# Self-attention scores with 64-row tiles: sixteen matmuls of 128 columns instead of thirty-two of 64

## The chip, the cores and the metric

The kernel runs on one core of one Trainium2 chip. The metric is the device time of one execution in microseconds (us); the time of a kernel is the median of its runs. The engines are named as the profile names them: PE is the matrix engine (TensorE), with its weight loads shown apart as PEld, DVE is VectorE, ACT is ScalarE, POOL is GpSimd, and SP is SyncE, which only issues transfers here.

## What is computed

One decoder layer in float32 on an input of 32 x 64 rows of 256 numbers: self-attention, cross-attention on a compressed key/value context, and a ternary feed-forward layer, each with a layer norm and a residual. The change is in the self-attention, which works along the first axis (32 positions, causal) for each of 64 sequences, with 16 heads of 16 numbers:

```python
qkv = jnp.einsum('lne,fe->lnf', x, weight_qkv)
q, k, v = jnp.split(qkv, 3, axis=-1)
q = q.reshape(l, n, h, dh) * jnp.asarray(SCALE, x.dtype)
k = k.reshape(l, n, h, dh)
v = v.reshape(l, n, h, dh)
attn = jnp.einsum('lnhd,mnhd->nhlm', q, k)
causal = jnp.tril(jnp.ones((l, l), dtype=bool))
attn = jnp.where(causal, attn, jnp.asarray(-jnp.inf, attn.dtype))
attn = jax.nn.softmax(attn, axis=-1)
out = jnp.einsum('nhlm,mnhd->lnhd', attn, v).reshape(l, n, e)
return jnp.einsum('lne,fe->lnf', out, weight_out)
```

## The kernel before

The work is cut into 16 tiles of 128 rows. In the first part of the program (up to about 117 us of the trace) every tile t holds four whole sequences of 32 positions, and the self-attention runs over the tiles; the second part is cross-attention and feed-forward over 16 tiles again and is not touched.

The order is written out by hand. Each engine has a function `step_a(i, p)` that is called for i = -2 to 19, and each handles several tiles in one step, so that the work is pipelined. Semaphores named `a_...` count finished tiles. In step i the engines do this, in this order:

- PE: scores of tile i (`scores_a`, L810), queries and keys of tile i + 1 (L775), values of tile i + 1 (L791), weighing of the values of tile i - 1 (`weigh_a`, L826), output projection of tile i - 2 (L837), transposes of tile i + 2 (L767).
- ACT: copies the queries of tile i + 1 out of PSUM (`qt`, L564), spreads the keys of tile i + 1 (`kx`, L578), takes the exponentials of tile i (`pe`, L559), copies the even heads' result of tile i - 1 (`ot_even`, L553), then the values of tile i + 1 (`vs`, L569) and the transposed input of tile i + 2 (`xt`, L547).
- DVE: adds the mask to the scores of tile i (`sm`, L1172), row maxima (L1178), the 32 x 32 transposes of tile i - 1 (L1191), standardises tile i + 2, residual, statistics of tile i + 3, sums of the exponentials of tile i (`rs`, L1182), merges the heads of tile i - 1 (`ot`, L1204), reciprocals (L1186). Steps 1 to 3 have some preparation of feed-forward weights behind that (`setup_a`).
- POOL: subtracts the maxima (`sd`, L292) and multiplies by the reciprocals (`pn`, L299).
- SP: loads the input of a later tile, stores a finished one, and loads in steps 5 to 14 one 512 KB block of weights or context per step.

A head has only 16 numbers, and the smallest block of rows that PE can address apart is 32. So two heads share a block of 32 rows, and ACT writes the keys twice, into `kx[..., j, :]` for j = 0 and 1, each time scaled by a column of the table `parity` that is 1 on the rows of one head and 0 on those of the other. One matmul then takes 32 rows of `qt` (stationary) against 64 columns of `kx` (the two copies) and gives the scores of two heads of one sequence. There are 4 row blocks, 4 sequences and 2 groups of 128 rows: 32 matmuls per tile. In float32 each becomes two weight loads and two matmul records, so the trace shows 64 of each. The row block r sets the PSUM bank of `quad`, the sequence n its 32 partitions.

The scores of tile i wait for four things: queries and keys of tile i, the mask of tile i - 1, and, since `quad` is also where the weighing of the values writes, the merge of the heads of tile i - 2 (`need(eng, a_o, t - 1)`), which DVE does in step i - 1. Below, S0 to S15 are the times at which the scores of tiles 0 to 15 start.

Of the kernel before, what the change touches and what calls it, by code (L numbers as in the profile page):

```python
# [7 lines left out]
P = 128  # L8
E = 256
KT = E // P  # L10
NT = 16
L, N = 32, 64
H = 16
DH = 16
# [4 lines left out]
HP = H // 2  # L19
# [10 lines left out]
ALU = mybir.AluOpType  # L30
ACT = mybir.ActivationFunctionType
# [6 lines left out]
def need(eng, sem, count):  # L38

    if count > 0:  # L40
        eng.wait_ge(sem, count)
# [25 lines left out]
def upto(t):  # L67

    return min(t, NT)
# [14 lines left out]
def decoder_layer(nc, x, ctx_t, seg, w_qkv_t, w_out_t, w_kvc, w_kvc_t, w_dq, w_uq_t, w_qr,  # L84
                  w_uk_t, w_kr, w_uv_t, w_o, w_ff, b_ff, ident_c, causal_c, parity_c,
                  cos_c, sin_c, sin_q_c, kidx_c, x1_dram, out):
    with ExitStack() as ctx:
        def sb(name, shape, dt=F32):
            return ctx.enter_context(nc.sbuf_tensor(name, shape, dt))

        def sem(name):
            return ctx.enter_context(nc.semaphore(name))

        bank = [ctx.enter_context(nc.psum_tensor(f"bank{i}", [P, 512], F32)) for i in range(4)]
        quad = ctx.enter_context(nc.psum_tensor("quad", [P, 4, 512], F32))
# [6 lines left out]
        table_loaded = sb("table_loaded", [P, 1])  # L102
        ln_eps = sb("ln_eps", [P, 1])
        causal = sb("causal", [P, L])
        parity = sb("parity", [P, 2])
        cos_t = sb("cos_t", [P, N])
        sin_t = sb("sin_t", [P, N])
        sin_q = sb("sin_q", [P, N])
# [44 lines left out]
        xh = sb("xh", [P, 2, E])  # L153
        xt = sb("xt", [P, 2, KT, P])
        qt = sb("qt", [P, 2, 2, P])
        kx = sb("kx", [P, 2, 2, 2, P])
        vs = sb("vs", [P, 2, E])
        sm = sb("sm", [P, 2, 1024])
        sd = sb("sd", [P, 2, 1024])
# [5 lines left out]
        pt = sb("pt", [P, 2, 1024])  # L165
# [15 lines left out]

        kvn = sb("kvn", [P, NT, BPT, KVC])
        qct = sb("qct", [QC, 2, P])
        ctxo = sb("ctxo", [P, 2, HP, P])
        x2, x2b, h3 = late[:, 0, :, :], late[:, 1, :, :], late[:, 2, :, :]
        stat3 = sb("stat3", [P, 2, 6])
        mv3 = sb("mv3", [P, 2, 2])
# [36 lines left out]
        a_s_ps, a_masked, a_max, a_diff, a_exp, a_sum, a_rec, a_norm, a_pt = (sem(s) for s in (  # L224
            "a_s_ps", "a_masked", "a_max", "a_diff", "a_exp", "a_sum", "a_rec", "a_norm", "a_pt"))
# [34 lines left out]
        a_kp = bank[2][:, 0:E].rearrange("p (f t) -> p f t", f=KT)  # L260
# [16 lines left out]
        rows = (slice(0, 64), slice(64, P))  # L277
# [258 lines left out]
        def _(eng):  # L536
# [34 lines left out]
            def keys(t, p):  # L571
                eng.wait_ge(a_k_ps, t + 1)
                need(eng, a_s_ps, t - 1)
                if t == 0:
                    eng.wait_ge(in_masks, 32)

                for j in range(2):
                    final = eng.activation(kx[:, p, :, j, :], a_kp, ACT.Copy, scale=parity[:, j:j + 1])  # L578
                final.then_inc(a_k, 1)

            def step_a(i, p):
                if live(i + 1):
                    queries(i + 1, 1 - p)
                    keys(i + 1, 1 - p)
                if live(i):
                    exps(i, p, L, SELF_SCALE, a_diff, a_norm, a_exp)
                if i >= NT - 1:
                    products_out(i, 0)
                if live(i - 1):
                    even_heads_out(i - 1, 1 - p)  # L590
                if live(i + 1):
                    values(i + 1, 1 - p)
                if live(i + 2):
                    x_t(i + 2, p, a_xt_ps, a_v_ps, a_xt, a_t)
                if i == 1:
                    eng.wait_ge(in_ident, 16)
                    eng.activation(ident_b[:, :], ident[:, :], ACT.Copy).then_inc(ident_b_made, 1)
                if i >= NT - 1:
                    products_out(i, 1)
                if i == NT + 1:  # L600
                    for g in range(3):
                        keys_out(g)
# [159 lines left out]
        def _(eng):  # L762
# [36 lines left out]
            def scores_a(t, p):  # L799
                eng.wait_ge(a_q, t + 1)  # L800
                eng.wait_ge(a_k, t + 1)


                need(eng, a_masked, t)
                need(eng, a_o, t - 1)
                eng.sem_inc(pe_begun, 1)
                for g in range(2):
                    for n in range(NPT):
                        for r in range(4):
                            final = eng.matmul(quad[32 * n:32 * n + 32, r, g * 64:g * 64 + 64],  # L810
                                              qt[32 * r:32 * r + 32, p, g, 32 * n:32 * n + 32],
                                              kx[32 * r:32 * r + 32, p, g, :, 32 * n:32 * n + 32],
                                              start=True, stop=True)
                final.then_inc(a_s_ps, 1)

            def weigh_a(t, p):

                eng.wait_ge(a_masked, upto(t + 2))
                eng.wait_ge(a_v, t + 1)
                eng.wait_ge(a_pt, t + 1)  # L820
                eng.sem_inc(pe_begun, 1)
                ptv = pt[:, p, 0:512].rearrange("p (r g c) -> p r g c", r=4, g=2)
                for g in range(2):
                    for r in range(4):
                        for n in range(NPT):
                            final = eng.matmul(quad[32 * r:32 * r + 32, n, g * 64:g * 64 + 64],  # L826
                                              vs[32 * n:32 * n + 32, p, 32 * (4 * g + r):32 * (4 * g + r) + 32],
                                              ptv[32 * n:32 * n + 32, r, g, :], start=True, stop=True)
                final.then_inc(a_o_ps, 1)

            def project_a(t, p):
# [71 lines left out]
            def step_a(i, p):  # L903
                if live(i):
                    scores_a(i, p)
                if live(i + 1):
                    queries_a(i + 1, 1 - p)
                    keys_a(i + 1, 1 - p)
                    values_a(i + 1, 1 - p)
                last_steps = i >= NT - 1  # L910
                if last_steps and live(i - 2):
                    project_a(i - 2, p)
                if last_steps:
                    make_products(i, 0)
                if live(i - 1):
                    weigh_a(i - 1, 1 - p)
                if live(i - 2) and not last_steps:
                    project_a(i - 2, p)
                if live(i + 2):

                    need(eng, a_q, i + 2)
                    transpose_x(i + 2, p, a_xh, a_xt, i + 2, a_t, a_xt_ps)
                if last_steps:
                    make_products(i, 1)
                if i == NT + 1:
                    for g in range(NG):
                        keys(g)
                    key_rows(0)
# [195 lines left out]
        def _(eng):  # L1124
# [42 lines left out]
            def mask_a(t, p):  # L1167
                if t == 0:
                    eng.wait_ge(in_masks, 32)
                eng.wait_ge(a_s_ps, t + 1)  # L1170
                need(eng, a_diff, t - 1)
                eng.tensor_tensor(sm[:, p, 0:512].rearrange("p (r g m) -> p r g m", r=4, g=4),  # L1172
                                  quad[:, :, 0:P].rearrange("p r (g m) -> p r g m", g=4),
                                  causal[:, None, None, :].to_broadcast([P, 4, 4, L]), ALU.add).then_inc(a_masked, 1)

            def row_max(t, p, width, masked, done, half=None):
                eng.wait_ge(masked, t + 1 + (half == 1))
# [212 lines left out]
def shape_constants():  # L1390

    half = R // 2
    inv_freq = (np.float32(1.0) / np.power(np.float32(10000.0), np.arange(half, dtype=np.float32) / np.float32(half))).astype(np.float32)
    ang = (np.arange(N, dtype=np.float32)[:, None] * inv_freq).astype(np.float32)
    cos, sin = np.cos(ang).T, np.sin(ang).T
    row = np.arange(P)
    return {
        "ident_c": np.eye(P, dtype=np.float32),
        "causal_c": np.where(np.arange(L)[None, :] <= (row % L)[:, None], 0.0, NEG).astype(np.float32),
        "parity_c": ((row // DH % 2)[:, None] == np.arange(2)[None, :]).astype(np.float32),  # L1400
        "cos_c": np.concatenate([cos, cos, cos, cos]).astype(np.float32),
        "sin_c": np.concatenate([-sin, sin, -sin, sin]).astype(np.float32),
        "sin_q_c": np.concatenate([sin, -sin, sin, -sin]).astype(np.float32),
        "kidx_c": np.tile(np.arange(N, dtype=np.float32) + LOOKBACK // 2, (P, 1)),
    }
# [36 lines left out]
```

## Time and profile before

| | us |
|---|---|
| median of 3 runs | 358.84 (358.6 to 359.12) |
| the profiled execution | 356.51 |
| its span in the trace | 354.6 |
| self-attention part, first scores (S0) | 12.60 |
| S5, S6, S15 | 41.68, 47.59, 106.12 |

The times in the trace run from the start of the span. The profiled execution is 1.9 us longer than its span, and 2.3 us shorter than the median of the other runs. A row of the timeline merges instructions of one line that follow each other closely; a bracket says how long the engine sat idle before and what released it, and "issue" stands for an idle time that no semaphore in the profile explains.

### The profile page before, as it was taken

Reading aid. Unit: us, or ns where it says so; the run is one execution under the profiler, and the core shown is the slowest. Engines: PE = TensorE matmul, PEld = TensorE weight load, DVE = VectorE, ACT = ScalarE, POOL = GpSimd, SP = SyncE. Lnnn points to the kernel's source line nnn. Section 1 sums busy time; section 2 is a strip of 40 time slices with the busy share of each in tenths; the row PEclk is TensorE's granted clock in tenths of the full one; section 3 lists DMA queues with packets and bytes.
Section 4 is the critical chain, followed back from the end, with each engine's and each line's share of the span. In section 5 each row is a group of like instructions: output and inputs, shape, how many; then the busy total and the mean of one; then the engine's idle time right before and its main releaser. Section 6 shows DMA issues by size and latency. Waiting matters only on the chain.

```text
span 354.6 us, 14288 instructions
## 1 busy us (share of the span) xinstructions
PE 322.7 (91%) x5988; PEld 273.5 (77%) x5988; DVE 278.3 (78%) x581; ACT 161.5 (46%) x359; POOL 173.9 (49%) x224
## 2 busy tenths in 40 slices
PE   8988998889899986799999999999999999998771
PEld 8777877767777555789888988988898898887550
DVE  1599876777775444889999999989998999997854
ACT  1554353344353665343364356336436534633341
POOL 1354444344425077255556566555655755464532
PEclk9999999999999999989999999999999999999896
DMA  4440633533431115451232133023213302321000
GB/s 129 135 104 10 187 110 108 162 95 113 144 93 33 59 46 118 106 138 39 54 91 61 35 91 92 21 72 91 61 35 91 82 18 71 76 53 27 16 18 30
DMA packets 21809, 27.61 MB, mean 78 GB/s; under 512 B 7473, under 2 KB 17265, under 8 KB 21745
## 3 DMA queue, kind: packets, MB, share of 16 engines
q1 hardware_dynamic: 21312, 26.61, 28.5%
q8 instruction: 48, 0.79, 1.0%
q14 instruction: 17, 0.13, 0.1%
q10 hardware_dynamic: 432, 0.08, 0.1%
HBM read 12.53 MB, written 4.19 MB: 47 GB/s over the span
## 4 chain that ended last, share of the span: by engine, by line
PE 74%; issue 9%; DVE 6%; DMA 5%; POOL 3%; ACT 2%; SPq 0%; POOLq 0%; DVEq 0%; ACTq 0%
PE bank L953 16%; PE bank L1031 16%; PE quad L974 10%; PE bank L775 6%; PE quad L988 4%; PE quad L1004 4%; DMA xall<-x 3%; PE bank L940 3%; PE quad L810 2%; PE bank L791 2%; PE quad L826 2%; PE bank L837 2%; PE bank L767 2%; POOL sd L292 1%; PE quad L875 1%
## 5 line engine op out<-in xcount | busy, mean ns | idle before, releaser
L299 POOL TENSOR_TENSOR pn<-pe,ri 128x512 f32<-128x512 f32 (+1 forms) x32 | 46.4, 1449 | 57.3 <-DVE ri L1186 57.3
L292 POOL TENSOR_TENSOR sd<-sm,mx 128x512 f32<-128x512 f32 (+1 forms) x32 | 46.4, 1450 | 47.5 <-DVE mx L1178 47.5
L1031 PE MATMUL bank<-wvo,ctxo 128*128 128x256 f32 x256 | 62.7, 393 | 1.9 <-ACT ctxo L658 1.6
L1031 PEld LDWEIGHTS bank<-wvo,ctxo 128*128 128x128 f32 x256 | 47.3, 194 | 8.4 <-ACT ctxo L658 2.3
L974 PE MATMUL quad<-kall,qq 64*64 64x64 f32 x2048 | 35.4, 225 | 5.5 <-issue 5.5
L974 PEld LDWEIGHTS quad<-kall,qq 64*64 64x64 f32 x2048 | 33.0, 140 | 7.7 <-issue 6.1
L679 ACT ACTIVATE hsq<-late 128x256 f32<-128x256 f32 x16 | 6.7, 418 | 66.7 <-DVE late L1165 66.7
L775 PE MATMUL bank<-xt,wqkv 128*128 128x128 f32 x256 | 32.8, 281 | 1.5 <-issue 0.9
L953 PE MATMUL bank<-qct,wq_latent 96*128 96x128 f32 x256 | 34.0, 276 | 0.0
L1182 DVE TENSOR_REDUCE rs<-pe 128x16 f32<-128x512 f32 (+2 forms) x33 | 30.2, 915 | 4.1 <-ACT pe L559 3.8
L775 PEld LDWEIGHTS bank<-xt,wqkv 128*128 128x128 f32 x256 | 29.8, 191 | 3.2 <-ACT xt L547 1.0
L953 PEld LDWEIGHTS bank<-qct,wq_latent 96*128 96x128 f32 x256 | 31.1, 192 | 0.8 <-issue 0.8
L1178 DVE TENSOR_REDUCE mx<-sm 128x16 f32<-128x512 f32 (+2 forms) x33 | 30.7, 929 | 1.1
L953 PE MATMUL bank<-qct,wq_rope 96*128 96x128 f32 x256 | 31.5, 276 | 0.0
L559 ACT ACTIVATE pe<-sd 128x512 f32<-128x512 f32 (+1 forms) x33 | 27.1, 820 | 7.9 <-POOL sd L292 7.7
L953 PEld LDWEIGHTS bank<-qct,wq_rope 96*128 96x128 f32 x256 | 30.0, 192 | 0.6 <-issue 0.4
L450 POOL TENSOR_TENSOR ve<-mv,ln_eps 128x1 f32<-128x1 f32 x48 | 10.6, 220 | 39.8 <-DVE mv L1160 39.6
L452 POOL TENSOR_TENSOR rstd<-ve,neg_half 128x1 f32<-128x1 f32 x48 | 27.0, 562 | 3.8
L1272 DVE TENSOR_TENSOR qq<-bank,cos_t 128x512 f32<-128x512 f32 x32 | 22.0, 686 | 3.7 <-PE bank L953 3.7
L648 ACT ACTIVATE pt<-quad 128x512 f32<-128x512 f32 x32 | 17.4, 594 | 14.3 <-PE quad L988 14.2
L1278 DVE TENSOR_TENSOR qq<-qq,q_sw 128x1024 f32<-128x1024 f32 x16 | 20.6, 1287 | 3.8 <-DMA q_sw<-q_sin 3.8
L674 ACT ACTIVATE qq<-bank 128x512 f32<-128x512 f32 x32 | 19.2, 601 | 6.2 <-PE bank L953 6.1
(125 smaller groups left out, 613.9 us busy)
## 6 DMA issues: line engine op xcount, KB each, us to landing
q_sw<-q_sin SPq DMA_DIRECT2D x64, 128.0 KB, 2.3
xall<-x SPq DMA_DIRECT2D x16, 128.0 KB
x_dram<-x SPq DMA_DIRECT2D x16, 128.0 KB
qq<-w_o SPq DMA_DIRECT2D x4, 512.0 KB, 5.2
xall<-x_dram SPq DMA_DIRECT2D x16, 128.0 KB, 2.3
out<-res SPq DMA_DIRECT2D x16, 128.0 KB, 2.1
kall<-kall SPq DMA_DIRECT2D x8, 128.0 KB, 2.3
wqkv<-w_qkv_t SPq DMA_DIRECT2D x3, 256.0 KB, 5.4
```

Of the source, the lines that this page charges most:

```text
L292: eng.tensor_tensor(heads_in(sd, p, width, half), heads_in(sm, p, width, half), mx[:, p, some, None].to_broadcast([P, some.stop - some.sta ...
L299: eng.tensor_tensor(heads_in(pn, p, width, half), heads_in(pe, p, width, half), ri[:, p, some, None].to_broadcast([P, some.stop - some.sta ...
L452: eng.tensor_tensor(rt[:, p, :], vet[:, p, :], neg_half[:, :], ALU.pow).then_inc(done, 1)
L559: eng.activation(heads_in(pe, p, width, half), heads_in(sd, p, width, half), ACT.Exp, scale=scale).then_inc(done, 1)
L775: final = eng.matmul(dst[:, f, :], wqkv[:, k, (f0 + f) * P:(f0 + f + 1) * P], xt[:, p, k, :], start=k == 0, stop=k == KT - 1)
L953: final = eng.matmul(bank[g][:, h * P:(h + 1) * P], w[:, 4 * g + h, :], qct[:, p, :], start=True, stop=True)
L974: final = eng.matmul(quad[64 * b:64 * b + 64, 2 + s, N * h:N * h + N], qq[rows[s], p, part, h, 64 * b:64 * b + 64], kall[rows[s], s ^ part ...
L1031: final = eng.matmul(b_y, ctxo[:, p, h, :], wvo[:, h, :], start=h == 0, stop=h == HP - 1)
L1178: eng.tensor_reduce(mx[:, p, half_heads(half)], heads_in(sm, p, width, half), AX.X, ALU.max).then_inc(done, 1)
L1182: eng.tensor_reduce(rs[:, p, half_heads(half)], heads_in(pe, p, width, half), AX.X, ALU.add).then_inc(done, 1)
L1272: final = eng.tensor_tensor(dst.rearrange("p h (b q) -> p (h b) q", b=BPT), src, table[:, None, :].to_broadcast([P, HP, N]), ALU.mult)
L1278: eng.tensor_tensor(qq[:, p, 1, :, :], qq[:, p, 1, :, :], q_sw[:, :, :], ALU.add).then_inc(b_q_rot, 1)
```

## The change

Four heads are handled in one matmul instead of two. ACT writes the keys four times, each copy scaled by a column of a wider table `parity` (now 6 columns: the two of before, which the even and odd heads' results still use, and four that pick one head out of four). The matmul takes 64 rows of `qt` against 128 columns of `kx` (four copies of 32 positions): 2 row blocks, 4 sequences, 2 groups, so 16 matmuls per tile and 32 weight loads with 32 matmul records. The scores now lie in two PSUM banks with 256 columns each instead of four with 128, and the mask instruction and the operand of the weighing matmuls follow that layout with as many elements and instructions as before. `kx` doubles, and `ctxo` (results of the cross-attention) takes the same memory later on.

```diff
-        kx = sb("kx", [P, 2, 2, 2, P])
+        kx = sb("kx", [P, 2, 2, 4, P])
...
-        ctxo = sb("ctxo", [P, 2, HP, P])
+        ctxo = kx[:, :, :, :, :].rearrange("p a g j t -> p a (g j) t")
...
-                for j in range(2):
-                    final = eng.activation(kx[:, p, :, j, :], a_kp, ACT.Copy, scale=parity[:, j:j + 1])
+                for j in range(4):
+                    final = eng.activation(kx[:, p, :, j, :], a_kp, ACT.Copy, scale=parity[:, 2 + j:3 + j])
                 final.then_inc(a_k, 1)
...
                 for g in range(2):
                     for n in range(NPT):
-                        for r in range(4):
-                            final = eng.matmul(quad[32 * n:32 * n + 32, r, g * 64:g * 64 + 64],
-                                              qt[32 * r:32 * r + 32, p, g, 32 * n:32 * n + 32],
-                                              kx[32 * r:32 * r + 32, p, g, :, 32 * n:32 * n + 32],
+                        for u in range(2):
+                            final = eng.matmul(quad[32 * n:32 * n + 32, u, g * P:g * P + P],
+                                              qt[rows[u], p, g, 32 * n:32 * n + 32],
+                                              kx[rows[u], p, g, :, 32 * n:32 * n + 32],
                                               start=True, stop=True)
...
-                ptv = pt[:, p, 0:512].rearrange("p (r g c) -> p r g c", r=4, g=2)
+                ptv = pt[:, p, 0:512].rearrange("p (u g v c) -> p u v g c", u=2, g=2, v=2)
...
-                                              ptv[32 * n:32 * n + 32, r, g, :], start=True, stop=True)
+                                              ptv[32 * n:32 * n + 32, r // 2, r % 2, g, :], start=True, stop=True)
...
-                eng.tensor_tensor(sm[:, p, 0:512].rearrange("p (r g m) -> p r g m", r=4, g=4),
-                                  quad[:, :, 0:P].rearrange("p r (g m) -> p r g m", g=4),
-                                  causal[:, None, None, :].to_broadcast([P, 4, 4, L]), ALU.add).then_inc(a_masked, 1)
+                eng.tensor_tensor(sm[:, p, 0:512].rearrange("p (u h m) -> p u h m", u=2, h=HP),
+                                  quad[:, 0:2, 0:E].rearrange("p u (h m) -> p u h m", h=HP),
+                                  causal[:, None, None, :].to_broadcast([P, 2, HP, L]), ALU.add).then_inc(a_masked, 1)
```

On ACT, one step of the self-attention of before: the queries, the two copies of the keys, then the exponentials and the even heads' result.

```order
L564 ACTIVATE qt<-bank1 128x256 [waits a_s_ps,a_q_ps]
L578 ACTIVATE kx<-bank2,parity 128x2x128 [waits a_s_ps,a_k_ps]
L578 ACTIVATE kx<-bank2,parity 128x2x128
L559 ACTIVATE pe<-sd 128x512 [waits a_norm,a_diff]
L553 ACTIVATE ot_even<-quad,parity 128x4x2x32 [waits a_o,a_o_ps]
```

The same place after the change (the lines are numbered two higher).

```order
L566 ACTIVATE qt<-bank1 128x256 [waits a_s_ps,a_q_ps]
L580 ACTIVATE kx<-bank2,parity 128x2x128 [waits a_s_ps,a_k_ps]
L580 ACTIVATE kx<-bank2,parity 128x2x128 x3
L561 ACTIVATE pe<-sd 128x512 [waits a_norm,a_diff]
L555 ACTIVATE ot_even<-quad,parity 128x4x2x32 [waits a_o,a_o_ps]
```

Nothing changes places; two more copies stand ahead of the exponentials, which work on another tile.

On PE, one step of before, from the scores to the projection.

```order
L810 MATMUL quad<-kx,qt 32x64 [waits a_o,a_masked,a_q,a_k]
L810 MATMUL quad<-kx,qt 32x64 x31
L775 MATMUL bank1<-xt,wqkv 128x128 [waits a_q,a_xt]
L775 MATMUL bank1<-xt,wqkv 128x128 x3
L775 MATMUL bank2<-xt,wqkv 128x128 [waits a_k]
L775 MATMUL bank2<-xt,wqkv 128x128 x3
```

And after the change.

```order
L813 MATMUL quad<-kx,qt 32x128 [waits a_o,a_masked,a_q,a_k]
L813 MATMUL quad<-kx,qt 32x128 x15
L777 MATMUL bank1<-xt,wqkv 128x128 [waits a_q,a_xt]
L777 MATMUL bank1<-xt,wqkv 128x128 x3
L777 MATMUL bank2<-xt,wqkv 128x128 [waits a_k]
L777 MATMUL bank2<-xt,wqkv 128x128 x3
```

The waits and the order are the same; 16 matmuls of twice the columns stand where 32 were.

## Rows read from the trace of the kernel before

**Rows 1.** The page's first part: busy time, share of the span and instructions
```profile
PE 322.7 (91%) x5988; PEld 273.5 (77%) x5988; DVE 278.3 (78%) x581; ACT 161.5 (46%) x359; POOL 173.9 (49%) x224
```

**Rows 2.** The page's DMA queues: packets, MB, share; this queue carries instructions
```profile
q8 instruction: 48, 0.79, 1.0%
```

**Rows 3.** Timeline of step 11: start, length, engine, line, names, count, idle before
```profile
80.71 0.61 DVE L1204 SCALAR_TENSOR_TENSOR ot<-quad,parity,ot_even 128x128 f32<-128x128 f32 x2 [0.26 <-ACT ot_even L553]
...
81.54 0.71 PEld L810 LDWEIGHTS quad<-kx,qt 32*32 32x32 f32 x64 [0.51 <-issue]
...
82.34 1.86 PEld L775 LDWEIGHTS bank<-xt,wqkv 128*128 128x128 f32 x16
...
84.12 0.73 PEld L791 LDWEIGHTS bank<-wqkv,xt 128*128 128x128 f32 x4
...
84.44 0.84 ACT L578 ACTIVATE kx<-bank,parity 128x256 f32<-128x256 f32 x2 [0.51 <-PE bank L775]
...
85.16 0.63 ACT L559 ACTIVATE pe<-sd 128x512 f32<-128x512 f32 x1
...
86.05 0.65 DVE L1182 TENSOR_REDUCE rs<-pe 128x16 f32<-128x512 f32 x1
86.08 0.47 ACT L553 ACTIVATE ot_even<-quad,parity 128x256 f32<-128x256 f32 x1 [0.29 <-PE quad L826]
...
86.62 0.60 DVE L1204 SCALAR_TENSOR_TENSOR ot<-quad,parity,ot_even 128x128 f32<-128x128 f32 x2
...
87.44 0.71 PEld L810 LDWEIGHTS quad<-kx,qt 32*32 32x32 f32 x64 [0.36 <-issue]
```

**Rows 4.** Timeline of weight loads in the cross-attention: a section of 64 x 64 tiles
```profile
205.15 0.65 PEld L1004 LDWEIGHTS quad<-pt,kvn 64*64 64x64 f32 x16
206.19 0.46 PEld L940 LDWEIGHTS bank<-xt,wdq 128*96 128x96 f32 x4 [0.39 <-issue]
```

**Rows 5.** Timeline of the first steps: keys of tile 0, tile 2's way, S2, S3
```profile
11.62 0.84 ACT L578 ACTIVATE kx<-bank,parity 128x256 f32<-128x256 f32 x2 [0.51 <-PE bank L775]
...
17.04 0.38 ACT L547 ACTIVATE xt<-bank 128x256 f32<-128x256 f32 x1
17.46 1.86 PEld L775 LDWEIGHTS bank<-xt,wqkv 128*128 128x128 f32 x16 [0.32 <-ACT xt L547]
...
22.55 0.71 PEld L810 LDWEIGHTS quad<-kx,qt 32*32 32x32 f32 x64 [1.25 <-issue]
...
28.43 0.71 PEld L810 LDWEIGHTS quad<-kx,qt 32*32 32x32 f32 x64 [0.34 <-issue]
...
31.69 1.05 POOL L292 TENSOR_TENSOR sd<-sm,mx 128x512 f32<-128x512 f32 x1 [2.20 <-DVE mx L1178]
```

**Rows 6.** Timeline of PE's weight loads from S5 to step 10, mostly behind pauses
```profile
41.68 0.71 PEld L810 LDWEIGHTS quad<-kx,qt 32*32 32x32 f32 x64 [0.93 <-issue]
...
47.59 0.63 PEld L810 LDWEIGHTS quad<-kx,qt 32*32 32x32 f32 x55 [0.36 <-issue]
...
48.70 0.16 PEld L810 LDWEIGHTS quad<-kx,qt 32*32 32x32 f32 x9 [0.48 <-issue]
...
54.08 0.24 PEld L810 LDWEIGHTS quad<-kx,qt 32*32 32x32 f32 x25 [0.39 <-issue]
...
55.09 0.48 PEld L810 LDWEIGHTS quad<-kx,qt 32*32 32x32 f32 x39 [0.77 <-issue]
...
65.98 0.23 PEld L826 LDWEIGHTS quad<-pt,vs 32*32 32x32 f32 x26 [1.08 <-issue]
...
72.40 0.61 PEld L826 LDWEIGHTS quad<-pt,vs 32*32 32x32 f32 x55 [0.74 <-issue]
...
76.29 1.86 PEld L775 LDWEIGHTS bank<-xt,wqkv 128*128 128x128 f32 x16 [1.02 <-issue]
```

**Rows 7.** Timeline of the last scores (S15) and the mask behind them
```profile
106.12 0.58 PEld L810 LDWEIGHTS quad<-kx,qt 32*32 32x32 f32 x48 [0.72 <-issue]
...
107.41 0.69 DVE L1172 TENSOR_TENSOR sm<-quad,causal 128x512 f32<-128x512 f32 x1 [1.08 <-PE quad L810]
```

More of the change, by code:

```diff
@@ L104, in decoder_layer @@
         causal = sb("causal", [P, L])
-        parity = sb("parity", [P, 2])
+        parity = sb("parity", [P, 6])
         cos_t = sb("cos_t", [P, N])
@@ L1399, in shape_constants @@
         "causal_c": np.where(np.arange(L)[None, :] <= (row % L)[:, None], 0.0, NEG).astype(np.float32),
-        "parity_c": ((row // DH % 2)[:, None] == np.arange(2)[None, :]).astype(np.float32),
+        "parity_c": np.concatenate([(row // DH % 2)[:, None] == np.arange(2)[None, :],
+                                    (row // DH % 4)[:, None] == np.arange(4)[None, :]], 1).astype(np.float32),
         "cos_c": np.concatenate([cos, cos, cos, cos]).astype(np.float32),
```

## The prediction

> **What bounds the kernel now.** I read the page's busy times first: PE is busy 91% of the span, ACT 46% [rows 1]. That average says nothing of the stage that changes, so I took the timeline of one step of the self-attention that has no unexplained pause, step 11 [rows 3]. The reader is to see there which event lets the next scores start. The merge of the heads ends at 86.62 + 0.60 = 87.22 and the scores start at 87.44, 0.22 later; one step earlier it is 81.32 and 81.54. So each step hangs on the merge, and the step is 5.90 us long. Two chains reach the merge almost together: the sums on DVE (86.05, back to back with the work ahead of them), and the `ot_even` copy on ACT, released by PE's weighing at 86.08 and done at 86.55. PE therefore counts in full: what its sections ahead of the weighing lose or gain, `ot_even` feels. The exponentials (85.16 to 85.79) have 0.26 us to spare ahead of the sums.
>
> Then I looked for pauses that no semaphore explains [rows 6]. The scores of S6 stop after 55 of 64 pairs and resume at 48.70, those of S7 stop after 25 and resume at 55.09. A step has 64 + 16 + 4 + 64 + 4 + 2 = 154 pairs of weight load and matmul, so the stops are 154 - 55 + 25 = 124 pairs or 248 instructions apart. The instruction queue moved 48 blocks for 2 x 5988 such records, 249.5 each [rows 1, 2]: PE pauses where the next block of its program has not arrived. Between resumptions lie 6.39 us (48.70 to 55.09), 6.42 (65.98 to 72.40) and 3.89 (72.40 to 76.29), so a block is ready some 3.9 to 6.4 us after PE entered the one before. The nine steps from S6 to S15 took 106.12 - 47.59 = 58.53 us [rows 6, 7], 5.4 more than nine times 5.90.
>
> **Part 1: the scores section, called X.** It takes 82.34 - 81.54 = 0.80 us for 64 pairs now [rows 3]. No row shows a 64 x 32 tile, so I bound it. In the cross-attention 16 pairs on 64 x 64 tiles with 256 columns take 206.19 - 205.15 = 1.04 us [rows 4]. Full-array pairs of 128 columns take (84.12 - 82.34) / 16 = 0.111 us each [rows 3]. At 0.222 for 256 columns, 16 pairs one at a time would be 3.55 us; four tiles at once give 4 x 0.222 = 0.89, and 0.15 is left for filling and emptying. Tiles of the same rows and other columns do work at once. With eight tiles at once, the new section is 32 / 8 = 4 rounds of 0.111 plus 0.15 = **0.60 us**. Upper end: the present section of 64 passes at 0.055 in 0.80 - 0.15 proves only 5.4 tiles at once, and with that the new one is 32 x 0.111 / 5.4 + 0.15 = 0.81. Lower end: 32 pairs at the present pace of 0.80 / 64 are 0.40. I take 0.60, since rows 4 have the same kind of tile, four passes deep, and keep 0.40 to 0.81.
>
> **Part 2: two more copies on ACT.** The pair at 84.44 is followed by the exponentials at 85.16, so one copy costs 0.36 [rows 3]. The two added ones put 0.72 us ahead of the exponentials of the other tile, and behind those wait the sums and the merge on DVE. The 0.26 us to spare is gone. The new step, term by term [rows 3]: section X; queries and keys until the copies begin, 84.44 - 82.34 = 2.10; four copies 1.44; exponentials 0.63; 0.03 to reach DVE (my estimate, from the 0.07 between the end of `ot_even` and the merge); sums until the merge begins 0.60 (0.57 now, 0.65 long); merge 0.60; start of the scores 0.22. That is X + 5.62 = **6.22 us**, against 5.90. The old chains would allow less: PE's chain to the merge becomes 5.90 - 0.20 = 5.70. PE gains 0.20 and ACT gives back more. Work that moves inside the slack and costs nothing: mask, maxima and subtraction start 0.20 earlier; the keys' copy is wanted by the scores about 2 us later than it ends; table, aliased memory and operand layouts add no instruction.
>
> **Part 3: the first steps.** The keys of tile 0 are waited for directly [rows 5]: S0 comes 0.72 later, queries and keys of tile 1 then 0.72 - 0.20 = 0.52 later. Behind their copies the exponentials of tile 0 come 0.52 + 0.72 - 0.05 = 1.2 later, and with them on ACT the `xt` copy at 17.04, which releases PE at 17.46. From there to S2 the new chain is 5.62 instead of 22.55 - 17.46 = 5.09. S2 is at 17.46 + 1.2 + 5.62 = 24.28: **1.73 later**. S2 to S3 goes from 5.88 to 6.22, +0.34. In the next two steps DVE's weight preparation rules: the subtraction ends at 31.69 + 1.05, 4.31 after S3, while the new copies end 0.60 + 2.10 + 1.44 = 4.14 after it, so nothing is added until S5. S5 to S6 goes from 5.91 [rows 6] to 6.22, +0.31. Sum at S6: 1.73 + 0.34 + 0.31 = **2.38 later**.
>
> **Part 4: S6 to S15.** Nine steps of 6.22 are 55.98 against 58.53: **-2.55**, provided the pauses go. A step now has 122 pairs, nearly one block of 124, so there is one block end per step instead of 1.24. Counting back and forth from the stop in S6 and taking 32 pairs out of each section, the ends fall late in the weighing for steps 2 to 7, then in projection and transposes, and from step 10 in the first third of the scores, 2 or 3 pairs later in each step. Blocks are then needed every 6.22 us, and two of the three measured waits were 6.39 and 6.42; in the weighing and behind it the wait hides in PE's new slack of 0.5 (6.22 - 5.70). I put 0.3 for the rest: **+0.3**.
>
> **Part 5: the end.** Behind S15 the mask starts 1.29 us later now, with one pause inside [rows 7]; without it, it is 0.60 + 0.11 = 0.71. The subtraction, exponentials and last merges hang on it. With an even chance that this block end pauses too, I take -0.4. The second part of the program keeps its block ends: 16 x 32 pairs are 1024 instructions, four whole blocks.
>
> **The sum.** 2.38 - 2.55 + 0.3 - 0.4 = -0.3 us. The profiled execution would go from 356.51 to 356.2; it was 2.3 below the median, which I carry along: 358.84 - 0.3, rounded with the terms' worth, gives **358.6 us**. A measurement of this kernel can tell about 0.2%, 0.7 us, from no change.
>
> **The rivals.** All share the wait on ACT and differ in what PE gives for it. X enters about 12 steps (13 sections, less those that DVE rules).
> Faster: the section is 0.50 or less. Then 12 x 0.10 more is saved, 357.4; at 0.40 it would be 356.2. For it: the present 0.80 is far above its four rounds of 0.055, so instruction pace counts, and there are half as many. A cheaper spread on ACT would help as well, down to PE's chain. 0.31.
> Slower: only 5.4 tiles overlap, X = 0.81, a step is 6.43. That is 12 x 0.21 = 2.5 more, 361.1. It turns slower than before by 0.7 us once X passes about 0.68. For it: rows 4 show four tiles at once, not eight. 0.22.
> Slower: the block ends, now at the same place in every step, pause each time by 0.3 or more: 9 x 0.3 = 2.7 against my 0.3, 361.0. For it: the waits of 6.4 in rows 6; against: the 3.89. 0.09.
> Slower: tiles of the same rows do not work at once. The new layout has two row blocks where there were four, so each would take 16 passes of 0.111 plus 0.15, X = 1.9, and the kernel 12 x 1.3 = 16 us more, 374. Rows 4 speak against it, as their two row blocks would need 8 x 0.222 = 1.8 and took 1.04. 0.04. The Trainium skill (TensorE: Matmul & The Clock Gate, Part 3, The mechanism) says that a weight load overlaps matmuls in flight only where the row group differs; by that rule this rival would be the outcome, and this trace disagrees with 1.04 us.
>
> **How the numbers follow.** No measurable change 0.34, faster 0.31, slower 0.22 + 0.09 + 0.04 = 0.35. The likeliest single case is mine, 358.6. Its own range with X from 0.55 to 0.66 is 358.0 to 359.4. The range for 8 in 10 goes to the ends of X without the last rival: 356.4 to 361.3.
>
> **What would show it.** Right: in a step without a pause the exponentials start directly behind four copies, about 4.1 us after the scores; the sums show an idle time released by ACT; steps are 6.2 long; S2 is near 24.3; few pauses between S6 and S15, with S15 within 0.5 of 106. Wrong: a section far from 0.60, exponentials that do not wait, or a pause in every step.

## The result: slower by 0.9%

| | before | changed |
|---|---|---|
| median of 20 runs each | 357.01 us | 359.31 us |
| ratio, 95% interval | | 1.0087 (1.0055 to 1.0118) |
| profiled execution | 356.51 us | 359.73 us |
| its span | 354.6 us | 357.9 us |

The forecast was 358.6 us and no measurable change; the ratio says 2 to 4 us more than before. (Over 20 runs the kernel before has a median 1.8 us under that of the three runs shown first.) The ratios, here and below, leave out the few executions in a slower state, over 1.5% above the fastest of the same kernel. The page of the changed kernel, busy times and the queue that carries instructions:

```profile
PE 320.9 (90%) x5476; PEld 269.8 (75%) x5476; DVE 278.7 (78%) x581; ACT 171.6 (48%) x391; POOL 173.9 (49%) x224
...
q8 instruction: 44, 0.72, 0.9%
```

PE lost 512 pairs and four instruction blocks, ACT gained 32 copies and 10 us of work [rows 1, 2]. Now the same kind of step that [rows 3] showed, step 7 of the changed kernel, in the timeline (start, length, engine, line, names, count, idle before):

```profile
57.05 0.43 PEld L813 LDWEIGHTS quad<-kx,qt 64*32 64x32 f32 x32 [0.88 <-issue]
...
57.68 1.86 PEld L777 LDWEIGHTS bank<-xt,wqkv 128*128 128x128 f32 x16 [0.20 <-issue]
...
59.77 1.57 ACT L580 ACTIVATE kx<-bank,parity 128x256 f32<-128x256 f32 x4 [0.51 <-PE bank L777]
...
61.21 0.64 ACT L561 ACTIVATE pe<-sd 128x512 f32<-128x512 f32 x1
...
61.73 0.49 ACT L555 ACTIVATE ot_even<-quad,parity 128x256 f32<-128x256 f32 x1
...
61.88 0.69 DVE L1185 TENSOR_REDUCE rs<-pe 128x16 f32<-128x512 f32 x1 [0.36 <-ACT pe L561]
...
62.48 0.60 DVE L1207 SCALAR_TENSOR_TENSOR ot<-quad,parity,ot_even 128x128 f32<-128x128 f32 x2
...
63.31 0.43 PEld L813 LDWEIGHTS quad<-kx,qt 64*32 64x32 f32 x32 [0.68 <-issue]
```

The reader is to see the chain moving to ACT. The section takes 0.63 us (57.05 to 57.68) instead of 0.80. The copies last from 59.77 to the exponentials at 61.21, 1.44, back to back. The sums, which followed other DVE work before, now sit idle for 0.36 us until ACT's exponentials. The step is 63.31 - 57.05 = 6.26 us where it was 5.90.

Then the two places that answer to [rows 6]. First the weight loads of step 4, S4 to S5:

```profile
36.81 0.43 PEld L813 LDWEIGHTS quad<-kx,qt 64*32 64x32 f32 x32 [0.75 <-issue]
...
40.37 0.68 PEld L829 LDWEIGHTS quad<-pt,vs 32*32 32x32 f32 x60 [0.41 <-issue]
...
42.81 0.14 PEld L829 LDWEIGHTS quad<-pt,vs 32*32 32x32 f32 x4 [1.76 <-issue]
...
44.51 0.43 PEld L813 LDWEIGHTS quad<-kx,qt 64*32 64x32 f32 x32 [0.35 <-issue]
```

The weighing stops four pairs before its end for 1.76 us, and the step takes 7.70 us, 1.22 more than the 6.48 of before, where no pause stood. Second, a scores section late in the stage:

```profile
82.29 0.59 PEld L813 LDWEIGHTS quad<-kx,qt 64*32 64x32 f32 x32 [0.90 <-issue]
...
83.08 1.86 PEld L777 LDWEIGHTS bank<-xt,wqkv 128*128 128x128 f32 x16 [0.20 <-issue]
```

Its 32 loads are spread over 0.59 us instead of 0.43 and the section takes 0.79. Steps 10 to 14 all have that and take 6.42 to 6.44 us; steps 5 to 9 take 6.27.

Where the 3.3 us of the spans are, with the steps of the prediction's sum (the first key copy is at 11.62 before and at 11.10 in the changed run, so I count from it):

| stretch | before | changed | difference | forecast |
|---|---|---|---|---|
| until the first key copy | 11.62 | 11.10 | -0.5 | 0 |
| first key copy to S2 | 10.93 | 12.68 | +1.75 | +1.73 |
| S2 to S3 | 5.88 | 6.27 | +0.39 | +0.34 |
| S3 to S5 | 13.25 | 14.46 | +1.21 | 0 |
| S5 to S6 | 5.91 | 6.27 | +0.36 | +0.31 |
| S6 to S15 | 58.53 | 57.23 | -1.30 | -2.25 |
| behind S15 | 248.5 | 249.9 | +1.4 | -0.4 |

Two of these lines are off by about 1 us each, and the last by 1.8. The experiments take them in turn. Every ratio below is to the kernel before, measured beside it on the same chip.

### The profile page after: what moved, and what is told of

Its sections match the earlier page's. It is cut to its first block, busy times and chain, and to the rows that moved or that the text cites. A ratio compares the mean times of both kernels' runs of the same rounds, so it can differ in the third digit from the quotient of the medians.

```text
span 357.9 us, 13296 instructions
## 1 busy us (share of the span) xinstructions
PE 320.9 (90%) x5476; PEld 269.8 (75%) x5476; DVE 278.7 (78%) x581; ACT 171.6 (48%) x391; POOL 173.9 (49%) x224
## 4 chain that ended last, share of the span: by engine, by line
PE 73%; issue 9%; DVE 7%; ACT 3%; POOL 3%; DMA 3%; POOLq 0%; DVEq 0%; ACTq 0%; SPq 0%
PE bank L1034 16%; PE bank L956 16%; PE quad L977 10%; PE bank L777 7%; PE quad L991 4%; PE quad L1007 4%; PE bank L840 3%; PE bank L943 3%; PE quad L813 2%; PE bank L793 2%; PE quad L829 2%; DVE ot L1207 1%; DMA xall<-x 1%; PE bank L769 1%; ACT kx L580 1%
## 5 line engine op out<-in xcount | busy, mean ns | idle before, releaser
L1034 PE MATMUL bank<-wvo,kx 128*128 128x256 f32 x256 | 64.3, 401 | 1.9 <-ACT kx L660 1.6
L1034 PEld LDWEIGHTS bank<-wvo,kx 128*128 128x128 f32 x256 | 48.4, 198 | 8.9 <-ACT kx L660 2.3
L580 ACT ACTIVATE kx<-bank,parity 128x256 f32<-128x256 f32 x64 | 25.1, 474 | 8.2 <-PE bank L777 8.2
```

Source lines behind the costliest of these rows:

```text
L1034: final = eng.matmul(b_y, ctxo[:, p, h, :], wvo[:, h, :], start=h == 0, stop=h == HP - 1)
```

## Is the longer step really ACT's doing?

**The ACT half alone.** The kernel before with four copies written, of which the matmuls read two (`ctxo` shares the memory as in the change).

```diff
-                for j in range(2):
-                    final = eng.activation(kx[:, p, :, j, :], a_kp, ACT.Copy, scale=parity[:, j:j + 1])
+                for j in range(4):
+                    final = eng.activation(kx[:, p, :, j, :], a_kp, ACT.Copy, scale=parity[:, j % 2:j % 2 + 1])
...
-                                              kx[32 * r:32 * r + 32, p, g, :, 32 * n:32 * n + 32],
+                                              kx[32 * r:32 * r + 32, p, g, 0:2, 32 * n:32 * n + 32],
```

> The ACT half alone: the old 32-row score matmuls, with four key copies written and the first two used. Theory A (each step hangs on ACT: copies, exponentials, sums, merge): a step without a pause is the section 0.80 us plus 5.65, so 6.45, the exponentials start directly behind the copies and the sums wait for ACT; S2 comes 1.9 to 2.1 us later than before, counted from the first key copy; S6 to S15 is 58 to 61 us, and the kernel 3 to 6 us slower than before. Theory B (the copies are hidden beside PE, and the loss comes from PE: the 64x32 tiles or the pauses at instruction blocks): steps stay at 5.90 plus the old pauses, S6 to S15 near 58.5, the kernel within 0.7 us of before.

Measured: 361.37 us, ratio 1.0102 (1.0041 to 1.0164). Steps without a pause are 6.44 and 6.45 us, S2 is 12.85 us after the first key copy (before 10.93), S6 to S15 takes 60.24. One step of it in the timeline:

```profile
45.67 0.71 PEld L810 LDWEIGHTS quad<-kx,qt 32*32 32x32 f32 x64 [0.89 <-issue]
...
48.57 1.57 ACT L578 ACTIVATE kx<-bank,parity 128x256 f32<-128x256 f32 x4 [0.51 <-PE bank L775]
...
50.01 0.65 ACT L559 ACTIVATE pe<-sd 128x512 f32<-128x512 f32 x1
...
50.69 0.69 DVE L1182 TENSOR_REDUCE rs<-pe 128x16 f32<-128x512 f32 x1 [0.42 <-ACT pe L559]
...
52.12 0.72 PEld L810 LDWEIGHTS quad<-kx,qt 32*32 32x32 f32 x64 [0.90 <-issue]
```

The sums wait for ACT here too, with the old matmuls. The copies alone cost 0.55 us per step, and theory B falls: they are not hidden. S6 to S15 still grew by only 1.71 us and not by 9 x 0.55, because the longer steps hide more of the waits for instructions: what stands above nine unpaused steps is 60.24 - 9 x 6.45 = 2.2 us, against 5.4 before.

**The PE half alone.** The changed kernel, with two copies written from tile 2 on.

```diff
-                for j in range(4):
+                for j in range(4 if t < 2 else 2):
```

> The PE half alone: the changed kernel with 16 matmuls of 128 columns, but from tile 2 on ACT writes only the first two of the four key copies, so two of every four heads are scored with keys left from an earlier tile. Theory A: without the two extra copies the step falls back to PE's and DVE's chains, 5.7 to 5.75 us; exponentials have slack again; S6 to S15 is 51.5 us without pauses and up to 57 if blocks of instructions are now waited for (one per step, needed every 5.7 us against waits of up to 6.4). Theory B: the step stays at 6.2 to 6.4 and S6 to S15 near 57.

Measured: 355.42 us, ratio 0.9932 (0.9896 to 0.9969). The best step takes 5.72 us, S6 to S15 54.19, between the bounds. So the matmul half is a gain of 0.17 us per step, as the shorter section says, and the copies more than take it away.

**Same work, other order on ACT.** If the extra copies hurt only because the exponentials stand behind them, they can go behind the exponentials.

```diff
                 if live(i - 1):
                     even_heads_out(i - 1, 1 - p)
                 if live(i + 1):
+                    more_keys(i + 1, 1 - p)
                     values(i + 1, 1 - p)
...
+            def more_keys(t, p):
+                for j in range(2, 4):
+                    final = eng.activation(kx[:, p, :, j, :], a_kp, ACT.Copy, scale=parity[:, 2 + j:3 + j])
+                final.then_inc(a_k, 1)
```

> The changed kernel with ACT's order altered: two key copies, the exponentials, the even heads' result, then the other two copies. Same work. Theory A: the exponentials start 0.72 us earlier in the step, the last copies end about 5.5 us after the scores' start, still ahead of the next scores; steps of 5.7 to 5.8 us without pauses, S6 to S15 52 to 56 us, and the kernel 2 to 6 us faster than the changed one, faster than before by up to 4. Theory B: S6 to S15 stays near 57.

Measured: 354.41 us, ratio 0.991 (0.987 to 0.9949): faster than both kernels. S6 to S15 is 54.07, as with the two copies left out. Step 7 of it in the timeline:

```profile
57.04 0.43 PEld L818 LDWEIGHTS quad<-kx,qt 64*32 64x32 f32 x32 [0.42 <-issue]
...
59.77 0.84 ACT L585 ACTIVATE kx<-bank,parity 128x256 f32<-128x256 f32 x2 [0.51 <-PE bank L782]
...
60.49 0.63 ACT L561 ACTIVATE pe<-sd 128x512 f32<-128x512 f32 x1
...
61.75 0.65 DVE L1190 TENSOR_REDUCE rs<-pe 128x16 f32<-128x512 f32 x1
61.79 0.83 ACT L575 ACTIVATE kx<-bank,parity 128x256 f32<-128x256 f32 x2
```

The exponentials start at 60.49 where the changed kernel has 61.21, the sums have no idle time, and the last copies end at 62.62, ahead of the next scores. Unpaused steps are 5.72 (steps 1 and 2; later ones are 5.78 at least), the pause in step 4 is still there and longer (8.50 us for the step).

**A control.** The kernel before with its two copies moved behind the exponentials and the even heads' result.

```diff
                 if live(i + 1):
                     queries(i + 1, 1 - p)
-                    keys(i + 1, 1 - p)
...
                 if live(i + 1):
+                    keys(i + 1, 1 - p)
                     values(i + 1, 1 - p)
```

> A control: the kernel before, with its two key copies moved behind the exponentials and the even heads' result on ACT. Theory A: the exponentials had 0.26 us of slack there, so steps without a pause stay at 5.90 and the kernel within 1 us of before; the gain of late_copies comes from taking the added wait away and not from this order by itself. Rival (the order by itself is worth it): steps of 5.7 or less.

Measured: 359.33 us, ratio 1.0022 (0.9983 to 1.006); unpaused steps 5.89, S6 to S15 58.73. The order is worth nothing where nothing waits for it.

## What the pauses are, and what they cost

**Moving the ends of the blocks.** Ninety more pairs in PE's warm-up let each instruction block end 90 pairs earlier in the steps.

```diff
-            for n in range(20):
-                eng.matmul(quad[:, n % 4, 0:P], ones[:, :], ones[:, :], start=True, stop=True)
+            for n in range(65):
+                eng.matmul(quad[:, n % 4, 0:P if n < 10 else 16], ones[:, :], ones[:, 0:P if n < 10 else 16], start=True, stop=True)
```

> The changed kernel with 90 more pairs of weight load and matmul in PE's warm-up (10 wide and 55 narrow matmuls where 20 wide were), so that the ends of PE's instruction blocks fall 90 pairs earlier in the program, in the queries, keys and values of steps 5 to 15. If the pause of 1.6 us in step 4 and the scores sections of 0.79 instead of 0.63 us in steps 10 to 14 come from the block ends: step 4 to 5 takes 6.5 us instead of 7.70, sections are 0.63 throughout, steps 6.27 throughout, S6 to S15 56.4 instead of 57.23, together about 2 us. If not: the same pause and the same 0.79 stay. The warm-up may cost up to 1 us at the start.

Measured: 375.51 us, ratio 1.0535 (1.0461 to 1.0609), and the loss is all ahead of the first scores: the 130 weight loads of 128 columns last 24.7 us.

```profile
0.99 24.71 PEld L936 LDWEIGHTS quad<-ones 128*128 128x128 f32 x130 [0.99 <-POOL ln_eps L447]
```

I had put that at 1 us, a miss. Most of it is the clock: from 5 to 8 us, at a granted clock of 1.00, 33 loads start, 0.09 us each; from 12 to 24 us, at 0.50, it is 60 loads, 0.20 each. The granted clock fell to 0.51 in the slice from 8 to 9 us, while PE issued these loads without a gap, each with a matmul of 16 columns, and was back at 1.00 from 32 us on. But the stage itself did as told: step 4 takes 6.58 us, every section from step 2 on 0.63, all steps behind it 6.27 but one (6.42), S6 to S15 56.57. So the pause in step 4 and the slow sections of steps 10 to 14 belong to the places where blocks end.

**The same shift with a cheap warm-up**, on 32 x 32 tiles:

```diff
+            for n in range(15):
+                eng.matmul(quad[:, n % 4, 0:P], ones[:, :], ones[:, :], start=True, stop=True)
+            for n in range(50):
+                r, c = 32 * (n % 4), 32 * (n // 4 % 4)
+                eng.matmul(quad[c:c + 32, n % 4, 0:32], ones[r:r + 32, 0:32], ones[r:r + 32, 0:32], start=True, stop=True)
```

> The changed kernel with the same shift and nothing else. Theory A: steps 6.27 throughout as in shifted_blocks, S2 to S15 about 1.9 us shorter than in the changed kernel (84.23), without the long warm-up of that run; the kernel 1 to 2 us faster than the changed one, so still 1 to 2 us slower than before, or level with it. Rival (the whole loss was pauses): level with or faster than before by over 1 us, with steps under 6.1.

Measured: 355.92 us, ratio 0.9955 (0.992 to 0.999). Steps are 6.27 with few exceptions (6.45 the longest behind S5), S2 to S15 takes 82.54 us against 84.23. The trace gives 1.7 us where I expected 1.9; the ratio fell by more, from 1.0087 to 0.9955, and the change with its blocks shifted is faster than the kernel before. I had expected it slower or level.

**Is it the shift that helps any kernel?** The kernel before, with the same warm-up:

> The kernel before with the same 90 more pairs in the warm-up as after_shifted. Block ends come 1.24 times per step there and drift through all sections, so a shift only moves them: theory A expects steps of 5.9 with as many pauses as before, S6 to S15 57 to 60 us and the kernel within 1.5 us of before. If instead the shift alone is worth what after_shifted gained (about 2 us or more), the comparison of the change has to be made against this kernel.

Measured: 357.7 us, ratio 0.9992 (0.9964 to 1.002), S6 to S15 59.25 with pauses in other steps. There the ends drift through all sections; a shift only deals them anew.

**The changed kernel again**, unaltered.

> The changed kernel once more, unaltered, on one chip with before_shifted. If the block ends fix the pauses, the self-attention repeats to 0.3 us: step 4 near 7.7 us, sections of 0.80 in steps 10 to 14, S6 to S15 57.2. The ratio to before should again be 1.004 to 1.012. If the 1.4 us that the part behind S15 was longer (249.9 against 248.5, with one stretch of 3.4 us more at half clock) belong to the change, they come again in the profile and the mean granted clock over the runs is lower than that of before; if they are chance, the part behind S15 is back at 247.5 to 248.5 and the clocks agree.

Measured: 359.52 us, ratio 1.0036 (1.0003 to 1.0069). The long sections, 0.78 to 0.84, come again at the end of the stage, from step 11 on. Step 4 is still worse, 8.84 us, and step 5 takes 6.74 instead of 6.27, so the stage did not repeat to the 0.3 us that I expected; the ratio, too, is a little below the 1.004 to 1.012 expected. The reason stands in a window behind the pause (length, busy time and count of PE, PEld, DVE, ACT and POOL, granted clock, DMA share, GB/s):

```profile
43.00:47.00 4.00, 3.86 (x43) 2.59 (x44) 0.85 (x4) 1.13 (x3) 1.05 (x1) 0.57 0.67 180
```

The granted clock is 0.57 there, mostly the lower of its two levels, 1.2 GHz, after PE had stood still for two microseconds in a weighing that does little work. The same four microseconds have 0.57 in late_copies and 0.61 in two_copies, behind pauses of 2.29 and 2.04 us, and 1.00 in the first profile of the changed kernel, behind its 1.76. So in some runs the pause costs the clock as well. The part behind S15, on the other hand, is back at 247.7 us: the 1.4 us that it was longer in the first profile, with 6.8 us at half clock around 335 us where before had 3.4, did not come again, and I put them down to that run. Over all runs the mean granted clock of the changed kernel was 0.9752 (three executions at 0.960 to 0.965 among them) and 0.9759, that of before 0.9784 to 0.981, with the shift 0.9803; how much of that is the pause's doing no single run shows.

The repeat also answers what the first trace left open, why the shift gained more than 1.7 us. S2 to S15 takes 85.73 us in it against 82.54 with the shift, 3.2 us, and the medians are 359.52 - 355.92 = 3.6 us apart. The pause in step 4 differs from run to run, and the first profile had caught a mild one.

**Why step 4?** Its pause ends at 42.81. In the changed kernel's transfers issued from 36 to 42 us (size, time to landing) stands this one, issued at 36.12:

```profile
late<-w_uq_t SPq DMA_DIRECT2D x1, 768.0 KB, 6.7
```

36.12 + 6.7 = 42.8. It is the largest load of the stage. I issued it one step earlier, behind the four smaller loads of step 3. It is issued at 25.47 us then, and SP issues nothing more until 35.19.

```diff
                 if i == 3:
...
                     eng.dma_start(wkr[:, :], w_kr).then_inc(in_cross_w, 16)
-                if i == 4:
                     eng.dma_start(wuq_t[:, :, :], w_uq_t).then_inc(in_cross_w, 16)
```

> The changed kernel with one load issued a step earlier: w_uq_t, 768 KB, in step 3 instead of step 4. In the changed kernel that load is issued at 36.12 us and takes 6.7, and PE resumes from its pause in the weighing at 42.81, the moment it has landed. Theory A' (the block of instructions queued behind the load, and the change put a block's end right behind it): the pause is gone, step 4 takes 6.5 to 6.8 us instead of 7.70 and 8.84, the sections of 0.80 in steps 10 to 14 stay (they have no such load), and the kernel is 1 to 2.5 us faster than the changed one. Rival (the pause belongs to the place in the program alone): step 4 stays over 7.5 us.

Measured: 358.15 us, ratio 1.001 (0.9973 to 1.0047). Step 4 falls to 6.30 us, in the weight loads:

```profile
37.14 0.43 PEld L812 LDWEIGHTS quad<-kx,qt 64*32 64x32 f32 x32 [0.75 <-issue]
...
40.70 0.71 PEld L828 LDWEIGHTS quad<-pt,vs 32*32 32x32 f32 x64 [0.41 <-issue]
...
43.44 0.43 PEld L812 LDWEIGHTS quad<-kx,qt 64*32 64x32 f32 x32 [0.75 <-issue]
```

The weighing has its 64 pairs in one piece, with the block ending where it ended before. Step 5 takes 6.86 now, with a pause of 1.07 in its weighing, so a part of the wait went to the next block, behind the next load. The long sections of steps 10 to 13 stay. The median is 1.2 to 1.4 us below the two of the changed kernel, but the interval overlaps that of the repeat. So this pause needed both: a block's end in a section of many short instructions (after_shifted moved it away), and the load ahead of the block (early_load moved that).

**When the block comes.** That PE resumed at the moment of the landing is a coincidence. Behind the same block's end, in after_again and late_copies, PE resumes 0.4 to 0.5 us after the same load has landed (36.23 + 6.5 against 43.13; 35.17 + 6.7 against 42.38), and in two_copies 0.5 us before (35.85 + 7.5 against 42.82). The profile shows the cause directly: each block is one packet of 16 KB in the queue "q8 instruction", and the DMA view of narrow windows gives its start to 0.05 us.

| trace, place | packet of the block starts | PE resumes | between |
|---|---|---|---|
| before, scores of S6 | 45.95 | 48.70 | 2.75 |
| before, scores of S7 | 52.36 | 55.09 | 2.73 |
| changed, weighing of step 4 | 40.20 | 42.81 | 2.61 |
| after_again, the same place | 40.73 | 43.13 | 2.40 |
| two_copies, the same place | 40.11 | 42.82 | 2.71 |
| late_copies, the same place | 39.80 | 42.38 | 2.58 |
| early_load, the same place | 38.17 | no stop (last pairs near 41.4) | |
| early_load, weighing of step 5 | 46.03 | 48.66 | 2.63 |

In ten traces, from 27 to 107 us, PE stops 27 times for 0.25 us or more inside a section, and each time it resumes 2.3 to 3.0 us after such a packet has started. In the changed kernel the packet comes at 40.20, at the end of the three microseconds in which the DMA engines were busiest (shares 0.79, 0.91 and 1.03 from 37 to 40 us) with this load and 256 KB issued just ahead of it; with the load gone it comes at 38.17. The long sections of steps 10 to 14 are another matter: there the packet had started 3.9 to 4.2 us before the section. What takes the 0.16 us in them no run shows.

## A version faster than both

**Both cures together**: copies behind the exponentials and the cheap shift.

> late_copies with 90 more pairs in PE's warm-up, now on 32x32 tiles (15 wide and 50 narrow matmuls for 20 wide), so that its block ends fall in queries, keys and values. Theory A (pauses come from where a block of instructions ends): the steps that took 8.50 and 6.90 us in late_copies (4 and 5) take 6.5 and 5.8, sections are 0.63, S6 to S15 is 51.5 to 52.5 us against 54.07, and the kernel is 3 to 5 us faster than late_copies, up to 7 faster than before. Rival (the pauses have another cause, a transfer or a semaphore): the same steps stay long.

Measured: 353.89 us, ratio 0.9883 (0.9844 to 0.9922). Step 4 takes 6.30 (8.50 without the shift), step 5 5.92 (6.90). But S6 to S15 is 53.78 and not 51.5 to 52.5: seven of the nine steps keep 0.1 to 0.6 us. Three of them, 6 to 8, have a stop of 0.3 us that ends 2.5 us after the packet of its block has started, so with 5.72 us per step a block is needed sooner than it comes; for the others no stop shows. That expectation was too good, and the gain over late_copies is 0.5 us in the medians. The two profiles show more in the stage, S0 to S15 falls from 92.63 us to 89.14, but late_shifted lost 1.9 ahead of S0, with a granted clock of 0.50 from 11 to 14 us; late_spread below has the same warm-up and no such stretch.

**And the loads a step earlier:**

```diff
-                if i == 5:
+                if i == 4:
                     eng.dma_start(wuk_t, w_uk_t).then_inc(in_cross_w, 16)
-                if i == 6:
+                if i == 5:
                     eng.dma_start(wuv_t, w_uv_t).then_inc(in_cross_w, 16)
-                if 7 <= i < 7 + NG:
-                    load_ctx(i - 7)
+                if 6 <= i < 6 + NG:
+                    load_ctx(i - 6)
```

with `w_uq_t` in step 3 as above.

> late_shifted with every large load of the self-attention issued one step earlier (w_uq_t in step 3, w_uk_t 4, w_uv_t 5, contexts 6 to 9; w_o stays in 11 to 14, so step 10 has none). Theory A': in late_shifted steps 4 to 12 average 6.06 us against 5.72 without a pause, since blocks are needed every 5.7 us and wait behind a load of 512 KB in each step; spreading them does not take the loads away, so I expect the same 53 to 54 us from S6 to S15 and at best 0.5 us less in all, with the one step without a load at 5.72. Rival (only the load's place relative to the block's end counts): pauses vanish or grow by over 1 us.

Measured: 351.94 us, ratio 0.9844 (0.9788 to 0.9899), the fastest kernel of the study. S6 to S15 is 53.71, unchanged, and the step without a load takes 5.79. The median is 1.9 us below that of late_shifted where I expected 0.5 at best, but the intervals of the two overlap. In the traces S0 to S15 takes 89.01 us against 89.14, so the stage gained 0.1 us from the earlier loads; the rest of the 3.0 us between the two spans lies ahead of S0 (12.72 against 14.60) and behind S15.

## Why the prediction was wrong

Point by point, in its own order.

- **The section, X** (forecast 0.60, bounds 0.40 to 0.81): measured 0.63. Right, as the sum with eight tiles at once and 0.15 for filling and emptying gives 0.60. The rival in which tiles of the same rows don't work at once (X = 1.9) is out; so is the one with 5.4 tiles. The Trainium skill (TensorE: Matmul & The Clock Gate, Part 3, The mechanism) says that a weight load overlaps matmuls in flight only where the row group differs; this trace disagrees, as 32 loads on two row groups start within 0.43 us, where 16 matmuls of 0.111 one after the other would last 1.8.
- **The step on ACT's chain** (X + 5.62 = 6.22): measured 6.26 in the rows above, of which the section is 0.63 and the rest 5.63. Right in mechanism and size. act_only gives 6.45 = 0.80 + 5.65 for the same chain, late_copies takes it away.
- **The first steps** (+1.73 to S2, +0.34, +0.31): +1.75, +0.39, +0.36. Right.
- **"Nothing is added until S5"**: wrong. S3 to S5 grew by 1.21 us, all of it in step 4, where PE stops for 1.76 (early_load, without the stop, takes 6.30 there, 1.40 less). I had read the block ends off [rows 6] and written that they fall late in the weighing in steps 2 to 7, but looked for pauses only where before had them, from S6 on, and by the three waits that it showed. I let waits in the weighing hide in PE's slack of 0.5 us, taking a block to be ready 3.9 to 6.4 us after PE entered the one before. Counted back 122 to 125 pairs from the stop, PE entered that block at about 34.7, so the next was ready 8.1 us later (an estimate). The largest load of the stage is issued in step 4, ahead of this block.
- **"I put 0.3 for the rest"** in S6 to S15: mis-sized. No pause came that lengthened a step (one of 0.34 us in the projection of step 7 cost nothing), but the scores of steps 10 to 14, where the count puts the block ends, are 0.16 us longer, five times, 0.8 us; and 9 x 0.05 came from the step.
- **The end** (-0.4): the mask started 0.81 us after S15 instead of 1.29, so -0.48, right. The +1.4 of the whole part did not come again in the repeat.

So the failed step is the term for the pauses: 0.3 us in the sum, for S6 to S15 alone, and nothing for the steps before, on the reason that the wait hides in 0.5 us of slack. In the profiled run it was 1.2 in step 4 and 0.8 at the end of the stage; in the repeat 2.4 in step 4 and 0.5 in step 5. With the block ends moved away, the same change measured 0.9955, that is 1.6 us faster than before by the ratio, on the side of the forecast of -0.3 (the kernel before with the same shift measured 0.9992). The rival that named this mechanism, block ends at the same place in each step, had a chance of 0.09 and a price of 0.3 per step; its place was wrong too, since one step paid most of it. I knew the mechanism and took it for a small correction to a difference of small terms.

That the forecast of 358.6 us lies only 0.7 under the 359.31 measured is luck. It was built on the 358.84 of three runs, and over 20 runs the kernel before has 357.01: the difference was forecast as -0.3 and came out at +2.3.

## What to carry to other kernels

Work added to an engine that is busy 46% of the time can cost most of its length if something late in the step stands behind it in that engine's order (here 0.55 of 0.72 us per step, given back by moving two copies); ask what is queued behind the added instruction, and put it behind that. Where a program changes its count of matmul instructions, all later block ends move: find the large transfers, and look whether a block's end now falls into a run of short matmuls right behind one; the packets of the blocks in the profile's DMA view say it without a run. A difference of a few tenths of a per cent between two kernels can be nothing but that, so shift the blocks once before judging an edit.

## What the runs showed of the hardware

- Tiles of the same rows work at once: 32 pairs of 128 columns on 64 x 32 tiles take 0.63 us, against 1.78 us for 16 pairs on the full array. That is at least 32 x 0.111 / 0.63 = 5.6 at a time on average; eight is an estimate, with 0.15 us for filling and emptying.
- In shifted_blocks, pairs of a weight load of 128 columns in float32 and a matmul of 16 follow each other every 0.09 us at a granted clock of 1.00 (5 to 8 us) and every 0.20 us at 0.50 (12 to 24 us). Loads of 32 columns take about 0.01 us each in a burst of 64 (0.71 us).
- The clock can fall while the profile shows PE busy throughout: in shifted_blocks it went from 1.00 to 0.50 at about 8 us, in the run of loads with narrow matmuls, and came back at about 32 us.
- PE resumed 2.3 to 3.0 us after the packet of its next block of instructions had started, at 27 stops in ten traces. Behind a load of 768 KB the packet started at 40.20 us, without that load at 38.17, and the pause of 1.76 us was gone.
- Pauses of 2.0 to 2.3 us on PE in the weighing were followed by four microseconds with a granted clock of 0.57 to 0.61, in three traces; one of 1.76 us was not.
